# Attention scores from two fp16 parts per head on 64-row TensorE tiles, in place of three bf16 parts on full-height tiles

**Profile.** How to read it: one execution, slowest core, us unless ns; L and a number is a source line. 1 busy time by engine, 2 the same in 40 slices (tenths; PEclk the granted TensorE clock), 3 DMA queues, 4 the chain that set the end, 5 groups by cost and what they waited for, 6 DMA issues and landing times.

```text
span 2049.6 us, 36362 instructions
## 1 busy us (share of the span) xinstructions
PE 1897.2 (93%) x12320; PEld 927.4 (45%) x12320; DVE 1424.7 (70%) x4350; ACT 854.3 (42%) x996; POOL 371.0 (18%) x366
## 2 busy tenths in 40 slices
PE   5699999998999989999899989999899999999898
PEld 3243555335553445435454344543445435553444
DVE  4785598755987559874798557976589765987244
ACT  1356422662236622465225642256331663226621
POOL 4211220231211211112211122011220221201100
PEclk9599999999999999999999999999999999999999
DMA  5620521205302143023232040320503205302000
GB/s 156 118 32 2 93 61 34 43 17 78 83 12 43 40 56 83 23 32 67 44 72 49 2 87 23 79 43 3 94 32 62 44 2 92 63 12 43 2 0 21
DMA packets 69824, 99.53 MB, mean 49 GB/s; under 512 B 13328, under 2 KB 32528, under 8 KB 69648
## 3 DMA queue, kind: packets, MB, share of 16 engines
q1 hardware_dynamic: 69648, 97.16, 24.6%
HBM read 62.79 MB, written 33.55 MB: 47 GB/s over the span
## 4 chain that ended last, share of the span: by engine, by line
PE 72%; issue 9%; DVE 8%; DMA 4%; ACT 3%; SPq 2%; POOL 1%; DVEq 0%; POOLq 0%; ACTq 0%
PE psum L475 17%; PE psum L524 11%; PE psum L571 11%; PE psum L546 9%; PE psum L464 5%; PE psum L429 5%; PE psum L491 5%; PE psum L382 3%; DMA k_st<-scratch 3%; ACT region L759 2%; PE psum L673 2%; PE psum L406 2%; DVE mx L1022 2%; SPq L325 2%; DVE mx L1018 2%
## 5 line engine op out<-in xcount | busy, mean ns | idle before, releaser
L759 ACT ACTIVATE region<-psum 128x1024 f32<-128x1024 f32 x576 | 560.8, 1024 | 337.7 <-PE psum L546 335.1
L1022 DVE TENSOR_REDUCE mx<-psum 128x1 f32<-128x512 f32 (+2 forms) x1120 | 578.9, 526 | 138.5 <-PE psum L524 127.6
L475 PE MATMUL psum<-region,w 128*128 128x512 f16 x2048 | 519.8, 378 | 0.0
L524 PE MATMUL psum<-k_st,q_st 96*128 96x512 bf16 (+3 forms) x1536 | 449.7, 338 | 58.1 <-DMA k_st<-scratch 33.7
L752 ACT ACTIVATE region<-psum 128x512 f16<-128x512 f32 x256 | 153.1, 598 | 557.0 <-PE psum L475 445.2
L546 PE MATMUL psum<-q_st,k_st 99*128 99x512 bf16 (+3 forms) x1536 | 321.9, 329 | 16.3 <-DMA q_st<-m_parts 8.2
L571 PE MATMUL psum<-region,v_all 128*32 128x256 f32 (+3 forms) x4096 | 335.2, 419 | 0.0
L864 POOL TENSOR_SCALAR_AFFINE_SELECT region<-region 128x512 f32<-128x512 f32 x256 | 168.4, 677 | 831.5 <-ACT region L759 831.5
L524 PEld LDWEIGHTS psum<-k_st,q_st 96*128 96x128 bf16 x1536 | 138.3, 98 | 344.6 <-issue 74.2
L475 PEld LDWEIGHTS psum<-region,w 128*128 128x128 f16 x2048 | 195.1, 97 | 213.4
L1026 DVE CUSTOM_DVE_ANT_0 dump<-psum,tri_sb 128x128 bf16<-128x128 f32 x896 | 235.5, 281 | 0.0
(11 more groups left out here) (80 smaller groups left out, 1330.0 us busy)
## 6 DMA issues: line engine op xcount, KB each, us to landing
scratch<-parts SPq DMA_DIRECT2D x32, 768.0 KB, 4.0
q_st<-scratch SPq DMA_DIRECT2D x192, 128.0 KB, 5.3
k_st<-scratch SPq DMA_DIRECT2D x192, 128.0 KB, 7.6
x_in<-in_x SPq DMA_DIRECT2D x8, 1024.0 KB, 9.9
out<-y SPq DMA_DIRECT2D x16, 512.0 KB, 3.0
q_st<-m_parts SPq DMA_DIRECT2D x96, 8.0 KB, 1.9
region<-in_k SPq DMA_DIRECT2D x1, 1024.0 KB, 10.0
cos_sb<-in_cos SPq DMA_DIRECT2D x1, 512.0 KB, 5.5
```

What stands on the lines that cost most here:

```text
L475: mm = pe.matmul(psum[:, q, :], w1[:, c, o * P:(o + 1) * P], a[:, c, :], start=(c == 0 and i == 0), stop=(c == 7 and i == 1), skip_group_c ...
L524: mm = pe.matmul(psum[:, mx_bank(b, e), col:col + end - a], q_st[0:KR, buf, j, t * P:(t + 1) * P], k_st[0:KR, buf, j, a:end], start=True, ...
L759: act.activation(probs[:, U % RING, 2 * h:2 * h + 2, :], psum[:, 2 * h:2 * h + 2, :], ACT.Exp, scale=SCALE).then_inc(exp_done, 1)
L1022: op = dve.tensor_reduce(mx[:, g % 2, j, t, a // BANK:a // BANK + 1], psum[:, bank, col:col + wide], AX.X, ALU.max)
```

**Old kernel.**

- median of 3 runs: 2052.6 us (2050.03 to 2058.72)
- span of the profiled execution: 2049.6 us
- TensorE matmul busy: 1897.2 us (93%)
- VectorE busy: 1424.7 us (70%)
- ScalarE busy: 854.3 us (42%)
- GpSimd busy: 371.0 us (18%)
- mean granted TensorE clock: 0.966 of full speed
- chain that ended last: TensorE 72%, issue 9%, VectorE 8%, DMA 4%, ScalarE 3%

**Task.**

```python
# x: (8, 1024, 256); 16 heads of 16; wq, wk, wv, wo: (256, 256)
q, k, v = x @ wq, x @ wk, x @ wv            # split into heads
q, k = rope(q), rope(k)
scores = causal(q @ k.T / sqrt(16))         # per batch and head, 1024 x 1024
x = layernorm(x + softmax(scores) @ v @ wo)
h = s0 * concat([x, -x]) @ pm1(k0)          # pm1: True -> +1, False -> -1; 1024 features
h = relu(h) * 2
h = relu(s1 * h @ pm1(k1)) * 2              # 1024 x 1024
out = layernorm(x + s2 * h @ pm1(k2))       # 1024 -> 256
```

**Change tried.** Before the rotation's result is split, q and k are multiplied by a power of two that the chip derives from the largest x and the largest column sum of the absolute weights, so that they fit fp16; the exponential's scale undoes it. Two fp16 parts replace three bf16 parts, and three pairs of parts replace six: 48 rows of a head, 51 with the rows of the maximum. Two heads are stacked, at partitions 0 and 64, and the scores of each are a matmul on one 64-row half of the array. The two heads of a scores call alternate between the halves and write two banks; successive maxima units alternate likewise. The DMAs that stack parts and maxima are split in two by halves. The factors for the next batch are found in the middle of the maxima of the last head group: a reduce over x of 128 x 2048 elements, a matmul with ones, and five small VectorE operations. The core of the diff:

```diff
-Q_PARTS = (0, 1, 2, 0, 1, 0)
-K_PARTS = (0, 0, 0, 1, 1, 2)
+Q_PARTS = (0, 0, 1)
+K_PARTS = (0, 1, 0)
 KR = HD * len(Q_PARTS)
 KM = KR + 3
...
+M_UNIT = 256.0
+TOP = 6
+ROTATED = 1.5
+EXPONENT = 0x7F800000
...
 TURN_LATER = 2
+SCALE_LATER = 12
 MX_ORDER = []
 for g in range(G):
     for n in range(HG * NMX):
-        MX_ORDER.append((g, n // NMX, n % NMX))
+        MX_ORDER.append((g, 2 * (n % 2) + n // (2 * NMX), n // 2 % NMX))
         if g > 0 and n == TURN_LATER - 1:
             MX_ORDER.append((g - 1, None, None))
+        if g == G - 1 and n == SCALE_LATER - 1:
+            MX_ORDER.append((None, None, None))
 MX_ORDER.append((G - 1, None, None))
 MXB = len(MX_ORDER)
+SCALE_AT = MX_ORDER.index((None, None, None))
 TURN_AT = [MX_ORDER.index((g, None, None)) for g in range(G)]
...
-        parts = sb("parts", [P, 2, 3, S], BF16)
-        q_st = sb("q_st", [P, 3, HG, S], BF16)
-        k_st = sb("k_st", [P, 3, HG, S], BF16)
...
+        parts = sb("parts", [P, 2, 2, S], F16)
+        q_st = sb("q_st", [P, 3, 2, S], F16)
+        k_st = sb("k_st", [P, 3, 2, S], F16)
...
@@ -321,15 +349,20 @@
                         sp.wait_ge(stored[qk], b * 32 + 16 * c + 16)
                         sp.sem_inc(sp_passed, 1)
                     for r in range(len(Q_PARTS)):
-                        src = scratch[c, qk, parts_of[r], row:row + HG * HD, :].rearrange("(j d) n -> d j n", d=HD)
-                        sp.dma_start(st[r * HD:(r + 1) * HD, buf, :, :], src).then_inc(stacked[buf], 16)
+                        for a in range(2):
+                            heads = scratch[c, qk, parts_of[r], row + 2 * HD * a:row + 2 * HD * (a + 1), :]
+                            at = HALF * a + HD * r
+                            sp.dma_start(st[at:at + HD, buf, :, :], heads.rearrange("(j d) n -> d j n", d=HD))\
+                                .then_inc(stacked[buf], 16)
 
             def max_rows(b, g):
                 sp.wait_ge(m_split, b * 4 + g + 1)
                 sp.sem_inc(sp_passed, 1)
                 for r in range(3):
-                    sp.dma_start(q_st[KR + r:KR + r + 1, STACK_OF[g], :, :].rearrange("p j (t n) -> p (j t) n", n=P),
-                                 m_parts[:, r, :]).then_inc(m_rows, 16)
+                    for a in range(2):
+                        at = HALF * a + KR + r
+                        sp.dma_start(q_st[at:at + 1, STACK_OF[g], :, :].rearrange("p j (t n) -> p (j t) n", n=P),
+                                     m_parts[2 * T * a:2 * T * (a + 1), r, :]).then_inc(m_rows, 16)
...
+                    if g is None:
+                        pe.wait_ge(x_diag_done, b + 2)
+                        pe.matmul(psum[:, mx_bank(b, e), 0:P], ones[:, :], x_diag[:, :], start=True, stop=True,
+                                  skip_group_check=True).then_inc(mx_mm, 1)
+                        yield
...
                     for t, a, end, col in MX_UNITS[u]:
                         masked = first(b) and end == (t + 1) * P
+                        rows = slice(HALF * (j // 2), HALF * (j // 2) + KR)
                         mm = pe.matmul(psum[:, mx_bank(b, e), col:col + end - a],
-                                       q_st[0:KR, buf, j, t * P:(t + 1) * P], k_st[0:KR, buf, j, a:end],
+                                       q_st[rows, buf, j % 2, t * P:(t + 1) * P], k_st[rows, buf, j % 2, a:end],
                                        start=True, stop=not masked, skip_group_check=True)
...
@@ -534,18 +574,19 @@
             def scores_t(b, f, g, u, h):
 
                 if u == 0 and h == 0:
-                    pe.wait_ge(m_rows, b * 192 + 48 * (g + 1))
+                    pe.wait_ge(m_rows, b * 384 + 96 * (g + 1))
                 if g > 0 or u > 0:
                     pe.wait_ge(exp_done, b * 72 + 18 * g + 2 * u + h - 1)
                 elif f is not None:
                     pe.wait_ge(h_lo, f * 32 + 30 + 2 * h)
                 else:
                     pe.wait_ge(mx_read, MX_FIRST)
-                for i in range(2):
-                    for t, a, e, col in ST_UNITS[u]:
+                for t, a, e, col in ST_UNITS[u]:
+                    for i in range(2):
+                        rows = slice(HALF * i, HALF * i + KM)
                         mm = pe.matmul(psum[:, 2 * h + i, col:col + e - a],
-                                       k_st[0:KM, STACK_OF[g], 2 * h + i, t * P:(t + 1) * P],
-                                       q_st[0:KM, STACK_OF[g], 2 * h + i, a:e],
+                                       k_st[rows, STACK_OF[g], h, t * P:(t + 1) * P],
+                                       q_st[rows, STACK_OF[g], h, a:e],
                                        start=True, stop=True, skip_group_check=True)
                 mm.then_inc(st_mm, 1)
...
                     for j in range(HG):
                         mm = pe.matmul(psum[32 * j:32 * j + 32, 6 + bank, at:at + e - a],
                                        v_all[:, t, (HG * g + j) * V_ROW:(HG * g + j) * V_ROW + 32],
-                                       probs[:, (NU * g + u) % RING, j, col:col + e - a],
+                                       probs[:, (NU * g + u) % RING, 2 * (j % 2) + j // 2, col:col + e - a],
...
+            pe.wait_ge(x_diag_done, 1)
+            pe.matmul(psum[:, 0, 0:P], ones[:, :], x_diag[:, :], start=True, stop=True, skip_group_check=True)\
+                .then_inc(x_max_mm, 1)
             pe.wait_ge(w_qkvo_in, 16 * 7)
+            pe.wait_ge(w_abs_done, 1)
+            for c in range(NC):
+                mm = pe.matmul(psum[:, 1, :], ones[:, :], w_abs[:, c, :, :], start=(c == 0), stop=(c == NC - 1),
+                               skip_group_check=True)
...
-            def round_part(b, n, part):
-
-                if part == 0:
-                    act.wait_ge(stored[n % 2], b * 32 + 16)
-                    act.wait_ge(turned_done, b * 4 + n + 1)
-                    act.activation(parts[:, n % 2, 0, :], turned, ACT.Copy).then_inc(hi_done, 1)
-                else:
-                    act.wait_ge(rest_done, b * 4 + n + 1)
-                    act.activation(parts[:, n % 2, 1, :], rest, ACT.Copy).then_inc(mid_done, 1)
+            def round_hi(b, n):
+
+                act.wait_ge(stored[n % 2], b * 32 + 16)
+                act.wait_ge(turned_done, b * 4 + n + 1)
+                act.activation(parts[:, n % 2, 0, :], turned, ACT.Copy).then_inc(hi_done, 1)
...
                 act.activation(probs[:, U % RING, 2 * h:2 * h + 2, :], psum[:, 2 * h:2 * h + 2, :], ACT.Exp,
-                               scale=SCALE).then_inc(exp_done, 1)
+                               scale=exp_scale[:, 0:1]).then_inc(exp_done, 1)
...
+            act.wait_ge(w_qkvo_in, 16 * 7)
+            act.activation(w_abs[:, :, :, :], w_qkv[:, :, 1:3, :], ACT.Abs).then_inc(w_abs_done, 1)
...
-            pool.memset(k_st[96:128, :, :, :], 1.0).then_inc(pool_ready, 1)
+            pool.memset(k_st[:, :, :, :], M_UNIT).then_inc(pool_ready, 1)
...
             def times_sin(b, n):
                 pool.wait_ge(swap_done, b * 4 + n + 1)
                 if n or not first(b):
-                    pool.wait_ge(parts_done, b * 4 + n)
+                    pool.wait_ge(turned_done, b * 4 + n)
                 pool.tensor_tensor(rest, swapped, sin_sb[:, :], ALU.mult).then_inc(sin_done, 1)
 
-            def less(dst, a, b):
-                return pool.tensor_tensor(dst, a, b, ALU.subtract)
-
             def split(b, n):
 
                 pool.wait_ge(hi_done, b * 4 + n + 1)
-                less(rest, turned, parts[:, n % 2, 0, :]).then_inc(rest_done, 1)
-                pool.wait_ge(mid_done, b * 4 + n + 1)
-                less(parts[:, n % 2, 2, :], rest, parts[:, n % 2, 1, :]).then_inc(parts_done, 1)
+                pool.tensor_tensor(parts[:, n % 2, 1, :], turned, parts[:, n % 2, 0, :], ALU.subtract)\
...
                 if n or not first(b):
-                    dve.wait_ge(parts_done if n == 0 else rest_done, b * 4 + n)
-                dve.tensor_tensor(turned, ps, cos_sb[:, :], ALU.mult).then_inc(cos_done, 1)
+                    dve.wait_ge(parts_done, b * 4 + n)
+                dve.wait_ge(qk_scaled, b + 1)
+                scale = qk_scale[:, n % 2:n % 2 + 1]
+                dve.scalar_tensor_tensor(out=turned, in0=ps, scalar=scale, in1=cos_sb[:, :],
+                                         op0=ALU.mult, op1=ALU.mult).then_inc(cos_done, 1)
                 yield
                 dve.wait_ge(cos_done, b * 4 + n + 1)
                 dve.wait_ge(sin_done, b * 4 + n + 1)
-                dve.tensor_tensor(turned, turned, rest, ALU.add).then_inc(turned_done, 1)
+                dve.scalar_tensor_tensor(out=turned, in0=rest, scalar=scale, in1=turned,
+                                         op0=ALU.mult, op1=ALU.add).then_inc(turned_done, 1)
                 yield
                 if n >= 2:
                     return
@@ -931,13 +981,7 @@
                 dve.tensor_copy(parts[:, n % 2, 0, :], turned).then_inc(hi_done, 1)
```

(155 more changed lines are left out.)

**Outcome.** The kernel now needs 5.3% more time.

The changed kernel takes 2163.5 us (median of 4 runs, 2157.5 to 2166.1) against 2051.3 us before: a ratio of 1.053, 95% interval 1.050 to 1.055. It is 112 us slower. The profiled execution has a span of 2161.3 us, and the mean granted clock of TensorE fell from 0.966 to 0.922 of full speed.

The account below looks back on a forecast made before the run. The prediction took TensorE to bound both the MLP and attention. Its terms, -58 - 15 + 16 + 5, gave -52 us, hence a likeliest 2000 us with a range of 1955 to 2100 us.

Parts of the forecast that it names:

- The gain of paired scores: Attention: two heads side by side on the two halves save about 0.2 us over 36 units, 58 us in eight batches.
- The DMA's term: Maxima waiting for k's stack: shorter splits and two thirds of the bytes cut about half of 34 us, say 15 us.
- What was added: Reduce over x, small steps and a longer start: about 2 us a batch, 16 us; more DMAs about 5 us.
- twice as many DMAs of the maximum's rows: Rows of the maximum: twice as many DMAs add about 5 us.
- The risk: MLP: 64-row tiles between full-height matmuls cost 0.1 to 0.24 us per maxima unit, 57 to 136 us; over one in three.
- the likeliest case: Whole kernel: 2000 us, the MLP gaining nothing because a lone 64-row matmul between full ones streams its columns as before.
- that rival: MLP: the change of tile shape makes the kernel slower, about 2090 us; a little over one chance in three.

**Why the prediction was wrong.**

**The main cause of the outcome.** The kernel became 112 us slower (2051 to 2163 us) because the maxima matmuls, strewn one at a time between full-height matmuls, now use a 64-row half of the array. With only those put back to full height the changed kernel took 2013.5 us, 150 us less and 2% faster than the kernel before. The 150 us have two parts. The first, 94 us, is the switch of tile height: in the MLP, where TensorE has no idle time, a 64-row maxima matmul is followed after 0.32 us in place of 0.22, and the full one before it is followed 0.1 us later as well. One MLP has 75 such entries and 75 exits; at about 0.1 us each that is an estimated 15 us, and one MLP took 13.9 us more. The weights of the matmul after a switch are loaded only when it starts, where between matmuls of full height they are loaded 0.22 us ahead. Such a load takes 0.1 us, the size of the loss; that it is the whole of it was not tried by itself. The seven MLPs of the changed kernel took 96.9 us more than before, and the kernel before with 48 rows in place of 96 for the maxima in the MLP alone had the same slow MLPs (110.6 us for 96.4) and took 2166 us in one run. The second part, 54 us in attention, goes with the clock (187 us less at half speed), below.

On the weight load, the Trainium skill ("TensorE: Matmul & The Clock Gate", Part 3, "The mechanism") has, in a list, loads overlapping matmuls in flight only when their row group differs. The paragraph above the list in that section also has a load pulled ahead when it goes to a background weight buffer. These traces agree with the list for the switch, where the small tile shares its rows with the full ones, and for two matmuls on different halves, which start 0.01 us apart (rows below). They differ from it, and fit the paragraph, between matmuls of full height, which share all rows and still have their weights loaded 0.22 us ahead. The measurement decides: with the rows shared in both cases, it is the change of height that left the load unhidden.

**The gain of paired scores.** The prediction gave pairing 0.2 us a unit, 58 us in all. It was a real gain, smaller: the kernel with full-height maxima took 2049.3 us with the scores unpaired and 2013.5 us with them paired, 33 to 36 us. Two matmuls on different halves do run side by side, as the timeline of the changed kernel shows:

```profile
437.36 0.39 PE L587 MATMUL psum<-q_st,k_st 51*128 51x512 f16 x2
437.60 0.39 PE L564 MATMUL psum<-k_st,q_st 48*128 48x512 f16 x1
...
440.79 0.39 PE L564 MATMUL psum<-k_st,q_st 48*128 48x512 f16 x1
440.80 0.39 PE L587 MATMUL psum<-q_st,k_st 51*128 51x512 f16 x1
```

Two scores start at 437.36 and the next matmul at 437.60, 0.24 us for what took 0.43; a maxima matmul and a score start together at 440.8. The first head group of a batch went from 28.0 to 26.5 us, 0.17 us a unit. Part of what pairing frees is likely lost in waiting: in the attention of batch 1 TensorE was busy for 96% of the time before and 89% in the changed kernel.

**The DMA's term.** The prediction took 15 us off for less waiting of the maxima for k's stacked parts. That wait went from 33.7 to 3.0 us over the kernel, twice what was counted, and less traffic brought more in a place that the prediction did not name: from the last exponential to the MLP the eight batches took 41 us less. The kernel before stood still at the loop's back edge. Windows of the end of batch 1 before, then the same of after (DMA share second from the end):

```profile
472.00:480.00 8.00, 7.73 (x39) 6.49 (x37) 4.23 (x16) 1.53 (x2) 1.01 (x1) 1.00 1.10 138
480.00:488.00 8.00, 0.00 (x0) 0.00 (x0) 6.49 (x19) 0.00 (x0) 2.85 (x2) 0.61 1.08 138
```

```profile
526.00:534.00 8.00, 7.80 (x40) 6.85 (x40) 3.85 (x15) 2.08 (x3) 0.45 (x1) 1.00 0.30 86
534.00:542.00 8.00, 6.57 (x22) 3.02 (x20) 6.68 (x20) 1.02 (x1) 3.41 (x3) 1.00 0.01 3
```

Before, TensorE had nothing to run for 8.8 us while every DMA queue was full, waited for nothing that the profile shows, and then found its clock halved. It happened at the five passages from one loop turn to the next, for 7.1 to 8.8 us each (from the last matmul with w_o to the MLP 18 to 20 us there, 11 or less at the other passages). After, and in the kernel with all scores at full height and as many TensorE instructions as before, the queues were near empty and the gap was gone. That the instructions of the next turn came late because their loads stood behind the stacking DMAs fits this, but was not tried by itself.

**What was added.** The prediction put 16 us on the reduce over x, the small steps and the longer start. The reduce alone cost 19 us: with 8 in place of 2048 elements the kernel took 2144.1 us, and the 2.0 to 2.4 us that TensorE waited for it in each batch were all but gone. But the saving is not that wait: in batches 1 to 5 the half clock then lasted 3.4 us longer and attention took the same 116 us, and the gain came in batches 0, 6 and 7, which spent less time at half clock. The start became 7 us shorter, not longer. The 5 us for twice as many DMAs of the maximum's rows were near it: TensorE's matmuls waited for them 11.7 us over the kernel, where it had been 8.2.

**The risk.** The prediction named the change of tile height in the MLP, worked it out at 0.1 to 0.24 us for each of 81 maxima units, 57 to 136 us in all, and gave it a little over one chance in three, since the trace showed the cost for the 32-column tiles of the product with v only. It came true: 0.2 us for a lone unit, 0.17 on average, 97 us over the seven MLPs. This was the failed step: the likeliest case held that the 64-row tile would not pay what the trace had shown for the other tile shape. Nothing in the trace spoke for that exemption.

**What no term had.** The prediction put that rival at about 2090 us and ended its range at 2100, though the upper end of its own price, 136 us on top of the 2000 of the likeliest case, gives 2136. The clock was missing from both. Batch 0's attention went from 128.6 to 171.6 us, with 110 us at half clock for 12. The windows of it, first of the changed kernel, then of the one with full-height maxima (granted clock third from the end):

```profile
87.00:258.60 171.60, 161.61 (x971) 51.11 (x974) 90.64 (x176) 82.17 (x81) 25.93 (x34) 0.68 0.03 9
```

```profile
86.70:216.30 129.60, 117.42 (x971) 42.44 (x973) 88.48 (x176) 80.63 (x80) 25.91 (x34) 0.94 0.05 15
```

The kernel before with 48-row maxima in batch 0 alone took 2123.7 us and had 135 of 192 us of that batch's attention at half clock. So in batch 0 the low clock comes from the 64-row maxima.

In each later batch the clock fell to half around the start of the third head group, which took 37.7 to 38.3 us in batches 1 to 6 in place of 30.9. There the 64-row maxima are only part of it. In the four kernels that find the scales on the chip, the clock fell within 3 us of the small matmul with ones that does it (below, in batch 1 of the changed kernel, where the fall is at 450.1), in nearly every batch; in the kernel before and in its two variants it was at full speed through the third group of batches 1 to 7.

```profile
451.64 0.79 PE L552 MATMUL psum<-x_diag,ones 128*128 128x128 f32 x2 [2.44 <-DVE mx L1109]
```

With full-height maxima the half clock in attention lasted 7 to 14 us in most batches (20 in one), in the changed kernel 24 to 27 us. The wait for the reduce was not the trigger, since the fall stayed when the wait was gone; which part of the step is, was not tried.

**What to carry to other kernels.**

Before a matmul is cut to a part of the array's height, look at its neighbours in TensorE's order: alone between full-height matmuls it gained nothing here and cost about 0.1 us on each side, as much as a load of weights; the tiles that a kernel already has show this ahead of the change. Give it a partner, or pad it with zero rows to full height, which cost 0.4 us in an MLP of 96 here; tile only what runs in pairs. And where a stage's clock is full, ask what the change does to it before counting on the durations of the trace.

**What the runs showed of the hardware.**

- A matmul of 48 rows at partition 0 behaved like those on the 64-row halves, with bf16 as with fp16; with 80, 96 or 112 rows it behaved as one of full height, and its weights were loaded ahead of it. The switch cost 0.1 us on the way in and 0.1 us on the way out, at full clock.
- Three pairs of parts and six cost TensorE the same in the MLP (96.8 us with 112 rows, 96.4 with 96): rows up to full height were all but free.
- 64-row maxima between other shapes held the granted clock at half for 110 to 135 us of batch 0's attention, though the engine was recorded busy for 94 to 99% of it. In the MLP, among full-height matmuls, the same maxima left the clock at full speed.
- The exponential became slower when its scale is read from a tile in place of a constant: 1024 to 1116 ns for 128 x 1024 elements, in all kernels with the scale. The pages' lines, before and after:

```profile
L759 ACT ACTIVATE region<-psum 128x1024 f32<-128x1024 f32 x576 | 560.8, 1024 | 337.7 <-PE psum L546 335.1
```

```profile
L806 ACT ACTIVATE region<-psum,exp_scale 128x1024 f32<-128x1024 f32 x576 | 609.3, 1116 | 346.1 <-PE psum L587 345.1
```

That adds 48.5 us of busy time to ScalarE; what of it reached the end was not measured.
- With the DMA queues full (share 1.08) TensorE stood idle for 8.8 us at the loop's back edge; with a share of 0.30 and less it did not. That the one causes the other was not tried by itself.
